# One multimodal layer on eight cores: the image stage's constant row in four column groups, w_eff without one shift, and more filler products

## The chip, the cores and the metric

The kernel runs on the eight NeuronCores of one Trainium2 chip, in one launch. Each core computes its own four of the 32 batch items and they exchange nothing. The time is the device time of the slowest core, in microseconds. A core has five engines with queues of their own: TensorE (PE; its weight loads are shown as PEld), VectorE (DVE), ScalarE (ACT), GpSimd (POOL) and SyncE (SP), which here starts the transfers.

## The reference

For every item an image of 3 x 96 x 96 gives 36 tokens, and 128 text tokens come from an embedding table, all of width D = 192. The text goes through L = 4 encoder layers; then the joined 164 tokens go through a state-space layer and a layer of slot experts.

```python
# image tokens: x and four copies shifted by one pixel, in patches of 16 x 16
tokens = patchify(concat([x, right, left, down, up]), 16)      # [32, 36, 3840]
h_img = layernorm(tokens) * gamma + beta
h_img = h_img @ W + b                                          # [32, 36, 192]
# text: embedding, then 4 layers of windowed attention (12 heads) and a GELU FFN
h = concat([h_img, text_encoder(x_txt)], axis=1)               # [32, 164, 192]
h = h + ssm(layernorm(h))                                      # 16 states a channel, scan over tokens
h = h + slot_experts(l2norm(layernorm(h)))                     # 8 experts x 4 slots
```

## The kernel before

The work on a core is three blocks one after the other: the image stage with the text embedding (patch_embedding), the text encoder (text_encoder) and the state-space layer with the slots (ssm_and_slots). Between blocks every engine waits for the others. Within a block each engine has its own written order, and semaphores tie them together.

**Image stage.** The five shifted copies are never built. The four items are two tiles of 72 rows (patches) by 972 pixels (an 18 x 18 x 3 window in nine chunks of 108). w5 holds the projection's weights for each of the five shifts, [108, 5 shifts, 9 chunks, 192]; g5 and b5 hold gamma and beta in the same places. The token is rstd times (centred pixels times w_eff) plus a constant row, where w_eff = sum over shifts of g5 x w5, and the constant row = sum over shifts and chunks of b5 times w5, plus b. TensorE spreads some rows, transposes both tiles (L1268), and ScalarE copies them (xT). Then TensorE computes the constant row: for each of the five shifts five filler products (keep_busy, L1252, 128 x 512 in fp16, whose output nobody reads), a wait for that shift's transfer, and nine fp32 products (L1277) with a column of b5 broadcast to all 128 output rows, so that every partition gets the row. The bias product (L1279) and four fillers follow, then for each chunk, once VectorE has finished it, two products of the patches (L1285), one a tile. w_eff's first shift is made by ScalarE (L1225), the other four by 36 steps of VectorE (L1186), after the text embedding's work. ScalarE then waits for the first attention weights and converts them (L143 to L146), VectorE makes their low halves (first_attn_low), copies the constant row (L1194), and writes the tokens (L1199, two steps). SyncE starts all transfers in order: pixels, small rows, w5 by shift, then attention weights once they are zeroed, FFN weights and the rest. The image rows are sent back by SP in the next block (place_image).

**Text encoder.** Layer l handles the items g = 4l to 4l + 3 in an order written out by hand in the block of TensorE. Projections, scores in key-major form, the products with v (L454, whose outputs are 32 partitions in one of four column groups) and the FFN. Before scores_by_key TensorE waits for shifts that POOL makes (L959) from maxima that VectorE takes (L784). keep_busy(l, n) waits until the last key copy of the layer is done (s_ke at 4(l + 1)) and issues n fillers into bank 5 (L513). In the last layer fillers stand around ffn2(g + 3) and around front.to_channels, the transposes (L1498 to L1501) with which the third block's first input is made.

**The tail.** After the scan the third block ends with the work on the last pair of items: transposes, logits (L1664, L1665), factor rows (L1672), back_x for the pair before (L1749, L1750: sixteen records of 32 columns), back_token_logits (L1727), tail_d_transposed (L1680), fillers (L1610), back_x for the last pair, tail_c_transposed (L1688), the experts (L1696, ScalarE's GELU, L1703), the copy y_slots (L2152), and the outputs, which are stored one by one.

The lines that the change touches in the tail:

```python
for s in range(2):
    for m, (lo, hi) in enumerate(((0, P), (P, D))):
        nc.tensor.matmul(out, zn_t[:, s, lo:hi], d_tok[:, s, :], start=True, stop=False)
        last = nc.tensor.matmul(out, zn_i[:, s, lo:hi], d_tok[0:N_IMG, 2 + s, :], start=False, stop=True)
```

## Time and profile before

| | us |
|---|---|
| median of three runs | 423.41 |
| lowest and highest of them | 423.18, 425.99 |
| the profiled execution | 422.31 |
| its span on core 7, the slowest | 420.0 |
| the other cores' spans | 413.3 to 416.2 |
| text begins (first L344), core 7 | 50.33 |
| the copy y_slots (L2152), core 7 | 414.16 |

A row of the timeline gives the start and the duration from the span's start, the engine, the line of the kernel, the operation, the output and the inputs, the shape and type (for a product also rows * columns of the array) and the count that was merged into it; brackets at its end give the idle time of the engine before it and what ended it. An fp32 product is two records, a transpose one. PEclk is the clock that TensorE was granted, as a share of 2.4 GHz.

### The profile page before, as it was taken

To read this page: it belongs to the slowest core of one execution; us is meant where nothing else is said; L and a number is where in the kernel's file an instruction comes from. 1 tells how busy PE (TensorE), PEld (TensorE's weight loads), DVE (VectorE), ACT (ScalarE), POOL (GpSimd) and SP (SyncE) were. 2 spreads that over 40 slices of the span, in tenths; PEclk is the share of its full clock that TensorE was granted. 3 is DMA by queue.
4 is the path that set the end of the run, shared out by engine and by line. 5 is a ranking of instruction groups with operands and counts; after the bars stand their busy time and mean duration, and the time that the engine had idled before them with its cause. 6 is when DMAs were issued, how large, how long until landed. Compare 5 with 4: busy or idle time off the path is not lost. (4 is left out here: it accounts for less than half of the span.)

```text
span 420.0 us, 10631 instructions; the slowest of 8 cores (413.3 to 420.0 us)
## 1 busy us (share of the span) xinstructions
PE 357.0 (85%) x4083; PEld 263.1 (63%) x4083; DVE 335.1 (80%) x811; ACT 232.5 (55%) x506; POOL 169.0 (40%) x193
## 2 busy tenths in 40 slices
PE   1799878997889887899887998778798999699995
PEld 0388665867767677767686776756465555365463
DVE  3589553868798788788797887889999998999852
ACT  1611245957868768489487664865754522343141
POOL 4420016442156522444522645226265875375200
PEclk9999986999999999899999999999999999999976
DMA  6988245754530375501707002100000000000001
GB/s 107 184 212 192 69 128 143 173 152 118 114 47 4 99 189 106 130 2 37 213 2 144 15 5 59 39 2 1 2 1 2 1 2 0 0 2 0 2 0 50
DMA packets 17705, 28.83 MB, mean 69 GB/s; under 512 B 3208, under 2 KB 11761, under 8 KB 17656
## 3 DMA queue, kind: packets, MB, share of 16 engines
q1 hardware_dynamic: 17272, 27.65, 27.2%
q0 software_dynamic: 192, 0.39, 1.4%
q8 instruction: 33, 0.54, 0.5%
q14 instruction: 16, 0.13, 0.1%
q10 hardware_dynamic: 192, 0.11, 0.1%
HBM read 27.53 MB, written 0.50 MB: 67 GB/s over the span
## 5 line engine op out<-in xcount | busy, mean ns | idle before, releaser
L959 POOL TENSOR_TENSOR shift<-key_bias,neg_max 128x384 bf16<-128x384 bf16 x64 | 55.5, 896 | 51.0 <-DVE neg_max L784 51.0
L2251 POOL TENSOR_TENSOR y<-y,cstate 128x328 f32<-128x328 f32 x47 | 57.8, 1230 | 43.2 <-DVE cstate L2189 43.0
L1940 ACT ACTIVATE decay<-dt,a_neg 128x326 f32<-128x326 f32 x48 | 27.0, 565 | 47.6 <-DVE state L2181 46.0
L1603 PE MATMUL bank<-u,wC 128*128 128x328 f16 (+1 forms) x240 | 41.6, 304 | 9.5 <-DVE cstate L2189 8.3
L2181 DVE TENSOR_TENSOR_SCAN state<-decay,inp 128x328 f32<-128x328 f32 x48 | 42.3, 882 | 0.3
L1603 PE MATMUL bank<-u,wB 128*128 128x328 f16 (+1 forms) x240 | 41.4, 302 | 0.0
L1603 PEld LDWEIGHTS bank<-u,wC 128*128 128x128 f16 (+1 forms) x240 | 21.1, 97 | 26.6 <-DVE cstate L2189 17.4
L626 ACT ACTIVATE probsT<-txt_scores 128x768 f32<-128x768 f32 x32 | 26.0, 811 | 19.0 <-PE txt_scores L429 18.2
L784 DVE TENSOR_REDUCE neg_max<-txt_scores 128x6 f32<-128x768 f32 x32 | 29.2, 946 | 4.1 <-PE txt_scores L412 4.1
L1603 PEld LDWEIGHTS bank<-u,wB 128*128 128x128 f16 (+1 forms) x240 | 23.0, 97 | 12.0 <-issue 1.7
L944 POOL TENSOR_TENSOR rstd<-var_eps,half 128x1 f32<-128x1 f32 x16 | 10.4, 653 | 49.6 <-DVE var_eps L754 49.6
L487 PE MATMUL txt_scores<-xT,w 128*128 128x128 f16 (+1 forms) x360 | 23.1, 220 | 5.3 <-DVE xT L720 5.3
L487 PEld LDWEIGHTS txt_scores<-xT,w 128*128 128x128 f16 (+1 forms) x360 | 21.0, 98 | 7.2 <-DVE xT L720 7.2
L2170 DVE TENSOR_TENSOR inp<-bank,dtu 128x328 f32<-128x328 f32 x48 | 22.6, 472 | 3.0 <-PE bank L1603 2.9
L423 PE MATMUL txt_scores<-ident_bf,shift 128*128 128x128 bf16 x192 | 18.3, 219 | 7.2 <-POOL shift L959 7.2
L2189 DVE TENSOR_TENSOR cstate<-bank,state 128x328 f32<-128x328 f32 x48 | 23.2, 483 | 0.2
L598 ACT CAST xT<-txt_bank 128x128 f16<-128x128 f32 x32 | 8.4, 264 | 26.6 <-PE txt_bank L345 26.5
L454 PE MATMUL txt_bank<-probsT,v_sb 128*32 128x128 f32 x384 | 20.9, 286 | 0.0
L388 PE MATMUL txt_bank<-xT,w_qkv 128*128 128x128 f16 (+1 forms) x240 | 18.4, 235 | 2.7 <-DVE xT L720 2.7
L505 PE MATMUL txt_bank<-w,fT 128*128 128x192 f16 x198 | 18.1, 246 | 2.8 <-DVE fT L799 2.8
L935 POOL TENSOR_TENSOR rstd<-var_eps,half 128x1 f32<-128x1 f32 x16 | 9.6, 599 | 25.9 <-DVE var_eps L754 25.9
L799 DVE TENSOR_TENSOR fT<-fT 128x512 f16<-128x512 f32 (+1 forms) x32 | 19.5, 647 | 0.0
(344 smaller groups left out, 923.6 us busy)
## 6 DMA issues: line engine op xcount, KB each, us to landing
tok_w<-in_tok_w SPq DMA_DIRECT2D x5, 729.0 KB
w_qkv_raw<-in_wqkv SPq DMA_DIRECT2D x10, 240.0 KB
w_raw<-in_w SPq DMA_DIRECT2D x12, 192.0 KB
w_raw<-in_w SPq DMA_DIRECT2D x4, 576.0 KB
stage<-in_wB SPq DMA_DIRECT2D x12, 192.0 KB
stage<-in_wC SPq DMA_DIRECT2D x12, 192.0 KB
w_qkv_raw<-in_wqkv SPq DMA_DIRECT2D x4, 480.0 KB
w_raw<-in_w SPq DMA_DIRECT2D x4, 384.0 KB
```

The costliest lines, as they stand in the source:

```text
L454: last = nc.tensor.matmul(out, ones_v[:, at] if sums else v_sb[:, g % 2, pair, at], probsT[:, r, i, :], start=False, stop=(odd == 1), skip ...
L487: last = nc.tensor.matmul(out, w1[0:rows, a, c * P:(c + 1) * P], xT16[0:rows, w % 2, b, :], start=(k == 0), stop=(k == len(PASSES) - 1))
L626: nc.scalar.activation(probsT[:, r0:r0 + 2].rearrange("p r i s -> p r (i s)"), score[:, r0:r0 + 2, 0:3 * S], ACT.Exp).then_inc(s_exp, 1)
L784: nc.vector.tensor_reduce(neg_max[:, r0:r0 + 2, :], score[:, r0:r0 + 2, 0:3 * S].rearrange("p r (i s) -> p r i s", i=3), AX.X, ALU.max, ne ...
L799: nc.vector.tensor_tensor(fT16[:, w % 2, 1, lo:hi], fT[:, w % 2, lo:hi], fT16[:, w % 2, 0, lo:hi], ALU.subtract).then_inc(f_fl, 1)
L959: nc.gpsimd.tensor_tensor(shift[:, r], key_bias[:, g % B:g % B + 1, :].to_broadcast([P, 3, S]), neg_max[:, r].unsqueeze(2).to_broadcast([P ...
L1603: last = nc.tensor.matmul(bank[:, 0:W2T], w[0:r, a, n * P:(n + 1) * P], u16[0:r, j, b, :], start=(k == 0), stop=(k == len(PASSES) - 1))
L1940: nc.scalar.activation(decay[:, n % 2, :, 1:], dt[:, j, segment(n)].rearrange("p (s t) -> p s t", s=2)[:, :, 1:], ACT.Exp, scale=a_neg[:, ...
L2170: nc.vector.tensor_tensor(inp[:, n % 2, :], pb[n % 2][:, 0:W2T], dtu[:, j, segment(n)], ALU.mult).then_inc(s_in, 1)
L2181: nc.vector.tensor_tensor_scan(state[:, n % 2, :], decay[:, n % 2].rearrange("p a t -> p (a t)"), inp[:, n % 2, :], 0.0, ALU.mult, ALU.add ...
L2189: nc.vector.tensor_tensor(cstate[:, n % 2, :], pb[2 + n % 2][:, 0:W2T], state[:, n % 2, :], ALU.mult).then_inc(s_cs, 1)
L2251: nc.gpsimd.tensor_tensor(total, total, cstate[:, n % 2, :], ALU.add).then_inc(s_acc, 1)
```

## The change

In the image stage ScalarE also multiplies the second shift's weights by gamma, into a buffer of its own (w_one), and VectorE sums only the shifts 0, 2, 3 and 4 into w_eff. TensorE multiplies the patches by w_one too, into the same accumulators (18 more products), between the constant row's second and third shift. The constant row's 45 products get 32 output rows each instead of 128, and go in turn to four column groups of the array (partitions 0, 32, 64 and 96 of the bank), so that each group holds a part of the sum. VectorE copies the parts (const_parts); one product with a matrix of 1/32 adds the groups and spreads the sum over all partitions, the bias product follows it, and VectorE copies the result. The four fillers ahead of the patch products go. Fillers are added: eight in the first text layer ahead of scores_by_key(0, 0), for which keep_busy gets a parameter for the number of key copies it waits for; six and two at the end of the last layer; in the tail three in each back_x and two ahead of tail_d_transposed.

```diff
--- before.py
+++ after.py
@@ -506,9 +506,9 @@
                                                     start=(c + a + b == 0), stop=(c == NF - 1 and a == 1))
                     last.then_inc(f_2, 1)
 
-                def keep_busy(l, n):
-
-                    pe.wait_ge(s_ke, B * (l + 1))
+                def keep_busy(l, n, copied=B):
+
+                    pe.wait_ge(s_ke, B * l + copied)
                     for _ in range(n):
                         nc.tensor.matmul(bank[5][:], weights.qkv[:, l % 2, 0, 0:P], weights.qkv[:, l % 2, 0, 0:512], start=True, stop=True)
 
@@ -533,6 +533,8 @@
                     if l:
                         ffn2(g - 1)
                     attn_x_transposed(g + 2)
+                    if l == 0:
+                        keep_busy(l, 8, 2)
                     scores_by_key(g, 0)
                     scores_by_key(g, 2)
                     for u in range(B - 1):
@@ -575,10 +577,10 @@
                     else:
                         keep_busy(l, 4)
                         ffn2(g + 3)
-                        keep_busy(l, 5)
+                        keep_busy(l, 11)
                         pe.wait_ge(f_g, 2 * (g + 2) + 2)
                         front.to_channels(pe, 0, bank[3], bank[4])
-                        keep_busy(l, 2)
+                        keep_busy(l, 4)
 
             @block.scalar
             def _(act):
@@ -1074,6 +1076,7 @@
         pos = sb("pos", [P, D])
         emb_stats, emb_mv = sb("emb_stats", [P, B, 6]), sb("emb_mv", [P, B, 2])
         emb_var, emb_rstd = sb("emb_var", [P, B]), sb("emb_rstd", [P, B])
+        w_one, const_parts, group_share = sb("tok_w_one", [CH, NCH, D]), sb("tok_const_parts", [P, D]), sb("tok_group_share", [P, 1])
         s_mask, s_dve = sem("rows_loaded"), sem("txt_dve_steps")
         s_band, s_key = sem("band_made"), sem("key_row_made")
         s_spread, s_mult = sem("rows_spread"), sem("tok_mult_copied")
@@ -1119,6 +1122,7 @@
                 nc.vector.memset(ones[:], 1.0)
                 nc.vector.memset(ones_bf[:], 1.0)
                 nc.vector.memset(warm[:], 1.0)
+                nc.vector.memset(group_share[:], 1.0 / 32)
                 nc.vector.memset(half[:], -0.5)
                 nc.vector.memset(weights.w1_raw[:, 2], 0.0)
                 nc.vector.memset(weights.qkv_raw[:, 2], 0.0)
@@ -1179,7 +1183,7 @@
                 nc.vector.tensor_tensor(H[:], H[:], over(tb[7][:, 0:D]), ALU.mult).then_inc(s_dve, 1)
                 dve.wait_ge(s_dve, 5)
                 nc.vector.tensor_tensor(H[:], H[:], over(tb[7][:, D:2 * D]), ALU.add).then_inc(f_h, B)
-                for s in range(1, 5):
+                for s in range(2, 5):
                     dve.wait_ge(s_w5[s], 16)
                     dve.wait_ge(s_gw, s)
                     for c in range(NCH):
@@ -1188,11 +1192,13 @@
                             last.then_inc(s_gw, 1)
                     if s < 4:
                         last.then_inc(s_gw, 1)
+                dve.wait_ge(s_cp, 1)
+                nc.vector.tensor_copy(const_parts[:], tb[5][:, 0:D]).then_inc(s_const, 1)
                 weights.first_attn_low(dve, 0)
                 weights.first_attn_low(dve, 1)
-                dve.wait_ge(s_cp, 1)
-                nc.vector.tensor_copy(const_rows[:], tb[5][:, 0:D]).then_inc(s_const, 1)
-                dve.wait_ge(s_const, 1)
+                dve.wait_ge(s_cp, 2)
+                nc.vector.tensor_copy(const_rows[:], tb[5][:, D:2 * D]).then_inc(s_const, 1)
+                dve.wait_ge(s_const, 2)
                 for k in range(N_TILES):
                     dve.wait_ge(s_mm, k + 1)
                     dve.wait_ge(s_rs, k + 1)
@@ -1221,9 +1227,11 @@
                 nc.scalar.copy(consts["ident_h"][:], ident[:])
                 act.wait_ge(s_w, 80)
                 act.wait_ge(s_w5[0], 16)
-                for c in range(NCH):
-                    last = nc.scalar.mul(w_eff[:, c, :], w5[:, 0, c, :], g5[:, 0, c:c + 1])
-                last.then_inc(s_gw, 1)
+                for shift, w in ((0, w_eff), (1, w_one)):
+                    act.wait_ge(s_w5[shift], 16)
+                    for c in range(NCH):
+                        last = nc.scalar.mul(w[:, c, :], w5[:, shift, c, :], g5[:, shift, c:c + 1])
+                    last.then_inc(s_gw, 1)
                 act.wait_ge(s_zero, 1)
                 weights.first_attn_high(act)
 
@@ -1270,21 +1278,39 @@
                             last.then_inc(s_T, 1)
                 pe.wait_ge(s_w, 80)
                 pe.wait_ge(s_xT, 3 * N_TILES)
-                for i in range(5 * NCH):
-                    if i % NCH == 0:
-                        keep_busy(5)
-                        pe.wait_ge(s_w5[i // NCH], 16)
-                    nc.tensor.matmul(tb[5][:, 0:D], b5[:, i // NCH, i % NCH:i % NCH + 1].to_broadcast([CH, P]), w5[:, i // NCH, i % NCH, :],
-                                     start=(i == 0), stop=False)
-                nc.tensor.matmul(tb[5][:, 0:D], ones[0:1, :], b_row[:], start=False, stop=True).then_inc(s_cp, 1)
-                keep_busy(4)
-                for c in range(NCH):
-
-                    pe.wait_ge(s_gw, 4 + c + 1)
-                    for k in range(N_TILES):
-                        last = nc.tensor.matmul(tb[3 + k][0:R, 0:D], xT[:, k, c, :], w_eff[:, c, :], start=(c == 0), stop=(c == NCH - 1))
-                        if c == NCH - 1:
-                            last.then_inc(s_mm, 1)
+                def constant_row(shift):
+
+                    for c in range(NCH):
+                        i = shift * NCH + c
+                        group = slice(32 * (i % 4), 32 * (i % 4) + 32)
+                        last = nc.tensor.matmul(tb[5][group, 0:D], b5[:, shift, c:c + 1].to_broadcast([CH, 32]), w5[:, shift, c, :],
+                                                start=(i < 4), stop=(i >= 5 * NCH - 4), skip_group_check=True)
+                    return last
+
+                def patch_products(w, first, last_w):
+                    for c in range(NCH):
+                        if last_w:
+                            pe.wait_ge(s_gw, 4 + c + 1)
+                        for k in range(N_TILES):
+                            last = nc.tensor.matmul(tb[3 + k][0:R, 0:D], xT[:, k, c, :], w[:, c, :], start=(first and c == 0),
+                                                    stop=(last_w and c == NCH - 1))
+                            if last_w and c == NCH - 1:
+                                last.then_inc(s_mm, 1)
+
+                for shift in range(4):
+                    keep_busy(5)
+                    pe.wait_ge(s_w5[shift], 16)
+                    constant_row(shift)
+                    if shift == 1:
+                        pe.wait_ge(s_gw, 2)
+                        patch_products(w_one, True, False)
+                keep_busy(5)
+                pe.wait_ge(s_w5[4], 16)
+                constant_row(4).then_inc(s_cp, 1)
+                patch_products(w_eff, False, True)
+                pe.wait_ge(s_const, 1)
+                nc.tensor.matmul(tb[5][:, D:2 * D], group_share[:].to_broadcast([P, P]), const_parts[:], start=True, stop=False)
+                nc.tensor.matmul(tb[5][:, D:2 * D], ones[0:1, :], b_row[:], start=False, stop=True).then_inc(s_cp, 1)
         return place_image
 
 
@@ -1748,6 +1774,8 @@
                                 out = pb[1][0:hi - lo, m * 2 * SLOTS + s * SLOTS:m * 2 * SLOTS + (s + 1) * SLOTS]
                                 nc.tensor.matmul(out, zn_t[:, s, lo:hi], d_tok[:, s, :], start=True, stop=False)
                                 last = nc.tensor.matmul(out, zn_i[:, s, lo:hi], d_tok[0:N_IMG, 2 + s, :], start=False, stop=True)
+                                if s + m < 2:
+                                    keep_busy(pb[3], 1)
                         last.then_inc(K["x"], 1)
 
                     def scan_steps(j, first, last_pair):
@@ -1797,6 +1825,7 @@
                     tail_factor_rows(NPAIR - 1)
                     back_x(NPAIR - 2)
                     back_token_logits(NPAIR - 1)
+                    keep_busy(pb[3], 2)
                     tail_d_transposed(NPAIR - 1)
                     keep_busy(pb[3], 2)
                     back_x(NPAIR - 1)
```

## Rows read from the trace of the kernel before

**Rows 1.** The page's first line.

```profile
span 420.0 us, 10631 instructions; the slowest of 8 cores (413.3 to 420.0 us)
```

**Rows 2.** The timeline of core 7, the image stage.

```profile
19.12 2.29 PE L1252 MATMUL tok_bank<-tok_warm 128*128 128x512 f16 x5 [0.58 <-ACT tok_xT L1216]
...
19.46 3.22 ACT L1225 ACTIVATE tok_w_eff<-tok_w,tok_g 108x192 f32<-108x192 f32 x9
...
21.21 4.92 PE L1277 MATMUL tok_bank<-tok_w,tok_b 108*128 108x192 f32 x18
...
25.96 1.24 PE L1252 MATMUL tok_bank<-tok_warm 128*128 128x512 f16 x5
...
27.04 3.09 PE L1277 MATMUL tok_bank<-tok_w,tok_b 108*128 108x192 f32 x18
...
30.29 12.52 DVE L1186 SCALAR_TENSOR_TENSOR tok_w_eff<-tok_w,tok_g,tok_w_eff 108x192 f32<-108x192 f32 x36
...
40.38 1.00 ACT L143 ACTIVATE w_qkv<-w_qkv_raw 128x960 f16<-128x960 f32 x1 [17.70 <-DMA w_qkv_raw<-in_wqkv]
...
42.09 0.59 PE L1279 MATMUL tok_bank<-tok_b,tok_ones 1*128 1x192 f32 x2
...
43.48 6.02 PE L1285 MATMUL tok_bank<-tok_w_eff,tok_xT 108*72 108x192 f32 x36
...
49.28 0.74 DVE L1199 SCALAR_TENSOR_TENSOR tok_out<-tok_bank,tok_rstd,tok_const 72x192 f32<-72x192 f32 x2 [4.06 <-issue]
...
50.33 0.30 PE L344 MATMUL txt_bank<-ident,H 128*128 128x128 f32 x1 [0.84 <-PEq L1092]
```

**Rows 3.** Windows, core 7: length, busy time and records of each engine, PEclk, DMA.

```profile
52.20:55.60 3.40, 3.40 (x35) 3.40 (x34) 1.65 (x3) 0.66 (x2) 0.00 (x0) 0.50 0.32 73
65.90:72.70 6.80, 6.65 (x86) 4.33 (x81) 1.97 (x3) 3.85 (x7) 3.83 (x5) 0.50 0.68 185
403.80:414.00 10.20, 9.83 (x41) 7.43 (x41) 3.09 (x18) 4.64 (x16) 0.00 (x0) 0.50 0.01 2
```

**Rows 4.** Windows, core 0, the tail.

```profile
396.80:407.00 10.20, 10.04 (x45) 7.67 (x45) 3.79 (x20) 5.07 (x18) 0.00 (x0) 0.50 0.00 0
```

**Rows 5.** The timeline of core 7, the first scores_by_key.

```profile
62.91 0.33 PE L423 MATMUL txt_scores<-ident_bf,shift 128*128 128x128 bf16 x3 [1.95 <-POOL shift L959]
```

**Rows 6.** The timeline of core 7, the tail.

```profile
400.99 0.41 PE L1749 MATMUL bank<-d_tok,zn_t 128*128 128x32 f32 x2
...
403.26 0.43 PE L1727 MATMUL bank<-ident,logits_s 32*128 32x32 f32 x4
...
404.17 0.63 PE L1680 MATMUL bank<-ident,dexp 32*128 32x32 f32 x4 [0.48 <-DVE dexp L2121]
...
405.56 0.57 PE L1749 MATMUL bank<-d_tok,zn_t 128*128 128x32 f32 x2
...
409.15 0.84 PE L1688 MATMUL bank<-ident,cexp 128*32 128x128 f32 x4
...
409.91 2.07 PE L1696 MATMUL bank<-xt,wd 128*128 128x128 f32 x8
...
414.16 0.36 DVE L2152 COPY y_slots<-bank 128x192 f32<-128x192 f32 x1 [6.83 <-PE bank L1703]
```

**Rows 7.** The timeline of core 7, attention's products in column groups.

```profile
77.73 0.27 PE L442 MATMUL txt_bank<-pad_row,ones_row 1*128 1x256 bf16 x1
...
77.93 0.65 PE L454 MATMUL txt_bank<-probsT,v_sb 128*32 128x128 f32 x16
...
79.17 0.28 PE L454 MATMUL txt_bank<-probsT,ones_v 128*32 128x128 f32 x2
```

**Rows 8.** The timeline of core 7, the end of text.

```profile
280.96 0.30 PE L1498 MATMUL txt_scores<-ident,w_qkv_raw 128*128 128x128 f32 x1 [1.47 <-ACT w_qkv_raw L1485]
...
282.10 0.59 PE L513 MATMUL txt_bank<-w_qkv 128*128 128x512 f16 x2
...
282.62 0.42 ACT L1492 COPY w_qkv_raw<-txt_bank 64x328 f32<-64x328 f32 x1
```

## The prediction

> **What bounds the kernel now.** The page's first line comes first: the eight cores span 413.3 to 420.0 us, and the time is that of the slowest, core 7 [rows 1]. The profiled execution took 422.31 us against that span of 420.0, so 2.31 us lie around it; the median of the three runs is 423.41, 1.10 above the profiled one. The sum below is made on the profiled core 7 and then moved to the median by that 1.10.
>
> The timeline of the image stage is read next [rows 2]. The reader is to see two chains there. TensorE's begins at 19.12 with five fillers, goes five times through "five fillers, nine products of the constant row" (the second time 25.96 and 27.04, the last ends before the bias product at 42.09), and then runs the 18 products of the patches with the summed weights, 43.48 to 49.50. VectorE's is the 36 steps of w_eff from 30.29 to 42.81. TensorE's chain ends last; two L1199 steps and the change of block follow, and text begins at 50.33. ScalarE stands idle for 17.70 us before 40.38.
>
> The third view is the granted clock [rows 3, 4]. Core 7 is granted half (1.2 GHz) in 52.2 to 55.6, 65.9 to 72.7 and 403.8 to 414.0, core 0 in 396.8 to 407.0. Ahead of 65.9 TensorE had an idle gap of 1.95 us [rows 5], ahead of 403.8 a run of products of 32 columns [rows 6]. In the last stretch TensorE is on the path: from the d transposes at 404.17 on its instructions follow one another, with ScalarE's GELU in between, to y_slots at 414.16.
>
> **The image stage.** Fillers first: five at 19.12 take 2.09 us to the first product at 21.21, 0.42 each, which is 512 columns at 1.2 GHz; five at 25.96 take 1.08, 0.216 each, 2.4 GHz [rows 2]. Nine products of the constant row take 29.97 less 27.04, 2.93 us, 0.326 each, where 29.97 is 27.04 plus the same 4.01 us period that the five rows keep (25.96 to 42.09 is four periods of 4.01 and 0.09).
>
> The new form of these products, 32 output columns in one of four column groups, is not in this stage, but the same form runs in attention: 48 records, 24 fp32 products of 128 columns, from 77.93 to 79.45 [rows 7] (the first sixteen and the last two of them). That is 0.063 each, for 192 columns 0.095, and 0.86 for nine instead of 2.93 (1.7 at 1.2 GHz). Bounds: 0.73, a quarter of the wide products' time, and 2.93, no gain.
>
> Added are ScalarE's nine multiplications for w_one, as long as the nine at 19.46, 3.22 us, into its idle 17.70. They can begin at 22.68 if the second shift of w5 has landed; the trace has no landing time, but TensorE used it at 27.04, so they end between 25.90 and 30.26. Also added are 18 patch products of 6.02, one fp32 product for the group sum, and the bias product is moved to the end. Removed are nine VectorE steps (12.52/36 x 9 = 3.13) and four fillers behind the bias product.
>
> The sum with w5 in time: 19.12 + 2.09 + 1.7 (row 0) + 2.09 + 0.9 (row 1; before, too, the clock rose in this stretch, row 0 took 4.92 us against 3.09) = 25.9, when w_one is ready too. Then 6.02 to 31.9, three times 1.08 + 0.86 to 37.7, and 6.02 to 43.8. VectorE starts the last shift at 30.29 + 6.26 = 36.55 and ends it at 39.68, so each chunk is there before TensorE needs it. The group sum and bias, 2 x 0.33, give 44.4; the copy of the constant, taken as one L1199 step, 0.37, 44.8; two L1199 steps 0.74 and the block change 0.31, 45.9. Before it was 50.33: 4.4 us less. The waits added stand in front of nothing else: VectorE's first_attn_low, two steps behind ScalarE's conversions from 40.38, ends near 44, ahead of the constant's second copy; the copy of the parts stands before it and waits only for row 4, done at 37.7. SP's and POOL's queues are not passed by any moved step; SP's output of the image rows starts earlier by the same amount.
>
> If w5 lands as late as it can, everything behind w_one moves by 4.36 and the gain is zero; if the clock falls in that wait and 3.4 us of products (the shortest low stretch in rows 3) run at 1.2 GHz, another 1.7 is lost. So the bounds are -4.4 and +1.7. I take -3.3, the near end with w5 one quarter of its uncertainty late, since TensorE never waited for a shift of w5 in the trace.
>
> The Trainium skill speaks against part of this. "TensorEngine Tiling (Array Packing)", Key Properties, says that a change between tiling modes drains TensorE, and the change switches ten times between full fillers and groups. The trace shows the first group product starting at 77.93, before the full-width one of 77.73 has ended at 78.00 [rows 7], so I add nothing. "TensorE: Matmul & The Clock Gate", Measured speedup vs the span model, gives 2.38 times for three column tiles; an estimate from that is 1.23 for nine products, 0.4 more per row and 1.1 more on the sum's last three rows; rows 7 disagree.
>
> **The text filler, layer 0.** Eight fillers, 8 x 0.216 = 1.73, go into the idle 1.95 ahead of 62.91 [rows 5]; they wait for the second k copy. What is queued behind them is scores_by_key, which waits for POOL's shifts until 62.91 anyway: 0.2 us of cover is left. At 1.2 GHz they would take 3.4, 1.4 too long. What they can give: the low stretch 65.9 to 72.7 is 6.8 us, TensorE busy 6.65 of it [rows 3]; if it vanished, at most half, 3.4, is won, and less because its first half waits for POOL and ScalarE: 2.4. But after the fillers the same sparse work as before follows, so a fall may just come later, in dense work, and 3.4 us of that at 1.2 GHz cost 1.7. Bounds -2.4 and +3.1 (1.4 + 1.7); I take 0.
>
> **The end of text.** Six more fillers, 1.30, stand in the idle 1.47 ahead of the transposes at 280.96; the wait for ScalarE's rows hides them, with 0.17 to spare. Two more behind the pair at 282.10 move TensorE's last end from 282.69 to 283.12, while ScalarE's copy ends at 283.04 and the block cannot change sooner [rows 8]. Cost 0.1; at 1.2 GHz 0.8 more; a gain is excluded, as TensorE waits there for ScalarE anyway.
>
> **The tail.** Eight fillers are added: three inside each back_x and two ahead of tail_d_transposed. On core 7 the first back_x, at 2.4 GHz, takes 400.99 to 403.26, 2.27 us; the second, at 1.2 GHz, 405.56 to 409.15, 3.59 [rows 6]. With the clock kept at 2.4: the token transposes begin at 403.26 + 0.65 and take 0.43, to 404.34; two fillers to 404.77; the d transposes (before at 404.17, after an idle 0.48 for VectorE) and the two old fillers, 0.43 each, to 405.63, against 405.56 before: +0.1. Then back_x is 2.27 + 0.65 = 2.92 instead of 3.59, -0.7. The c transposes, 0.84, lose 0.2, as four small ones took 0.43 at 403.26 and 0.63 at 404.17. The four L1696 products halve from 2.07, -1.0. Of the 2.2 from there to y_slots (fillers, ScalarE's GELU, two L1703 products) I count 0.4, as ScalarE's part stays. Together -2.2. If the clock falls all the same, eight fillers of 0.42 less the idle 0.48 are +2.9. I take -1.9: the added fillers stand both ahead of 403.8 and in the stretch behind it, and core 0's low stretch [rows 4] lies at the same place of its own tail; 0.3 is kept for a core on which a part stays low.
>
> **Sum.** -3.3 + 0 + 0.1 - 1.9 = -5.1. On the profiled execution 422.3 becomes 417.2, on the median 423.4 becomes **418.3**. A measurement of this kernel tells about 1% (4.2 us) from no change: the line is at 419.2.
>
> **Rivals.**
> (a) The wait for w_one takes the place of the row products. ScalarE can't start the second conversion before its shift lands, TensorE idles, and the image stage gains 0.7 only. For it: nothing in the trace shows the shift there at 22.68. Against it: TensorE never waited for one. Total -0.7 + 0.1 - 1.9 = -2.5: 420.9.
> (b) The tail's clock falls anyway, the fillers cost 2.9. For it: the low stretch of both cores begins in this part [rows 4, 6], and three fillers a group are few. Total -3.3 + 0.1 + 2.9 = -0.3: 423.1.
> (c) The other side: the column groups do not run side by side here (or each switch to the full fillers costs what they win). Rows keep 2.93, and the 6.02 of w_one come on top: 29.97 + 6.02 + 3 x 4.01 + 6.02 = 54.0, and 2.1 behind it, 56.1, +5.8; with the tail -1.9 and 0.1 it is +4.0: 427.4. It decides from 1.9 us a row on, where the image's gain is gone. Rows 7 speak against it.
> (d) The text filler does more than I count and the low stretch of layer 0 goes: -2.4 more, 415.9. For it: the idle gap is filled; against: the sparse work behind.
>
> **How the numbers follow.** Forecast 0.47, (a) 0.20, (b) 0.16, (c) 0.07, (d) 0.10. All near ends together are -4.4 - 2.4 + 0.1 - 2.2 = -8.9, 414.5; the far side is (b) with a little of the text filler's cost, 423.8; (c) is left outside with part of the extremes. Range 414.0 to 423.8. Faster by over 1%: forecast, (d) and nothing of (a), 0.57. Within 1%: (a), most of (b), 0.34. Slower: (c) and the worst of (b), 0.09.
>
> **What would show it.** Right: nine L1277-like products in under 1 us; w_one's products starting near 26 on the slowest core; text beginning 3 to 4 us earlier; granted clock 1.00 in most of the ten us before y_slots; the second back_x near 2.9. Wrong: TensorE idle ahead of w_one's products beyond 28; constant rows over 1.5 us each; back_x over 4 us with the clock at half; in text a low stretch that begins later and covers the dense products.

## The result and the profile after

The changed kernel takes 424.89 us (median of 42 runs), the kernel before in the same sessions 423.85. The ratio is 1.0046, 95% interval 1.0025 to 1.0066; it leaves out executions in which the cores of a die had a lower clock, and so is not the quotient of these two medians. The change is slower by 0.5%, inside the 1% that I called no change, and not the 418.3 us that I forecast. It also lies above the range (423.8).

The profiled execution is a long one, 428.38 us (its cores span 420.2 us in the mean, those of all the runs that the ratio uses 418.3). Its page begins:

```profile
span 426.0 us, 10748 instructions; the slowest of 8 cores (416.7 to 426.0 us)
```

Before, the cores spanned 413.3 to 420.0 [rows 1]. So core 7 is not enough. For each of the eight cores I took the start of text, the first addition of attention, the first bn_stats (VectorE's first step of block three), the first and the last yg (the gated output of the scan, behind whose last step the tail begins), and y_slots, and averaged over the cores:

| mean of 8 cores, profiled execution | before, us | after, us |
|---|---|---|
| start of text | 48.6 | 46.9 |
| from there to the first attention addition | 25.6 | 26.1 |
| to the first bn_stats of block three | 195.6 | 195.9 |
| to the first yg | 70.7 | 72.8 |
| to the last yg | 48.9 | 49.6 |
| to y_slots | 20.3 | 22.9 |
| to the end | 5.8 | 6.1 |
| span | 415.5 | 420.2 |

The image stage won 1.7 us. The four steps from there to the last yg lost 3.5, the tail 2.6 and the outputs 0.3: +4.7 in this execution, which is more than the change costs on average (about 1 us of mean span over all the runs).

First the image stage of core 7, in its timeline, where TensorE's and ScalarE's lines stand together; it answers to [rows 2]:

```profile
19.60 2.09 PE L1286 MATMUL tok_bank<-tok_w,tok_b 108*32 108x192 f32 x18
...
23.88 3.22 ACT L1233 ACTIVATE tok_w_one<-tok_w,tok_g 108x192 f32<-108x192 f32 x9 [2.93 <-DMA tok_w<-in_tok_w]
...
23.90 1.16 PE L1286 MATMUL tok_bank<-tok_w,tok_b 108*32 108x192 f32 x18 [1.03 <-DMA tok_w<-in_tok_w]
...
27.15 7.75 PE L1295 MATMUL tok_bank<-tok_w_one,tok_xT 108*72 108x192 f32 x36 [2.09 <-ACT tok_w_one L1233]
...
35.91 1.16 PE L1286 MATMUL tok_bank<-tok_w,tok_b 108*32 108x192 f32 x18
...
38.19 1.16 PE L1286 MATMUL tok_bank<-tok_w,tok_b 108*32 108x192 f32 x18
...
41.56 6.07 PE L1295 MATMUL tok_bank<-tok_w_eff,tok_xT 108*72 108x192 f32 x36
...
49.96 0.30 PE L344 MATMUL txt_bank<-ident,H 128*128 128x128 f32 x1 [1.49 <-PEq L1095]
```

The column groups work: a row with its fillers has a period of 2.28 us (35.91 to 38.19) where it had 4.01. But ScalarE stood still 2.93 us for the second shift of w5, which landed at 23.88; TensorE waited 1.03 for it and then 2.09 for w_one. Just behind these waits, at 28.3, the clock fell: w_one's products took 7.75 here and 6.07 on the other seven cores. And the last bracket has grown from 0.84 [rows 2] to 1.49: the group sum and the bias product now come after the patch products, and VectorE's copy of the constant waits for them. Core 6 had no late shift and began text at 45.56, near the 45.9 of my sum with w5 in time.

The windows of core 7 and of core 0 (length, busy time of PE, PEld, DVE, ACT, POOL, PEclk, DMA share, GB/s) answer to [rows 3, 4]:

```profile
28.30:31.70 3.40, 3.40 (x13) 2.62 (x12) 3.29 (x7) 0.00 (x0) 0.00 (x0) 0.51 0.85 207
52.20:55.60 3.40, 3.40 (x36) 3.19 (x33) 1.27 (x3) 0.85 (x3) 0.00 (x0) 0.50 0.44 129
65.90:72.70 6.80, 6.32 (x85) 4.83 (x85) 2.30 (x4) 3.48 (x7) 3.25 (x5) 0.50 0.83 199
287.80:294.60 6.80, 6.80 (x16) 4.29 (x17) 4.74 (x11) 3.04 (x7) 1.70 (x4) 0.50 0.00 0
369.70:373.10 3.40, 3.40 (x15) 1.82 (x13) 2.64 (x5) 1.52 (x5) 2.30 (x2) 0.50 0.00 0
407.20:420.90 13.70, 13.68 (x58) 8.94 (x58) 3.32 (x18) 5.04 (x18) 0.00 (x0) 0.50 0.00 0
```

```profile
49.10:52.50 3.40, 3.40 (x38) 3.40 (x35) 1.48 (x3) 0.66 (x2) 0.00 (x0) 0.50 0.32 65
...
284.60:291.40 6.80, 6.80 (x14) 4.14 (x13) 4.16 (x10) 3.21 (x7) 0.45 (x1) 0.50 0.00 0
400.70:414.30 13.60, 13.58 (x56) 8.92 (x60) 3.51 (x19) 5.07 (x18) 0.00 (x0) 0.50 0.00 0
```

The half clock is now also at the start of text (before, core 7 alone of the eight had that stretch), it lasts 3.4 to 6.8 us in the projections of block three, where the step from bn_stats to the first yg is 71.8 to 73.4 us on the eight cores (70.7 on all of them before), and the tail's is 13.7 long instead of 10.2. The tail of core 7 [rows 6]:

```profile
404.08 0.41 PE L1775 MATMUL bank<-d_tok,zn_t 128*128 128x32 f32 x2
...
407.11 0.57 PE L1753 MATMUL bank<-ident,logits_s 32*128 32x32 f32 x4
...
409.97 0.47 PE L1775 MATMUL bank<-d_tok,zn_t 128*128 128x32 f32 x2
...
414.81 0.84 PE L1714 MATMUL bank<-ident,cexp 128*32 128x128 f32 x4
415.58 2.08 PE L1722 MATMUL bank<-xt,wd 128*128 128x128 f32 x8
...
419.82 0.36 DVE L2181 COPY y_slots<-bank 128x192 f32<-128x192 f32 x1 [8.37 <-PE bank L1729]
```

The first back_x takes 3.03 us at 2.4 GHz, near the forecast (2.92). The second takes 4.84 where 2.92 was forecast: 3.59 before, plus three fillers at half clock. The products behind it, 2.08, are as long as before (2.07).

### The profile page after: what moved, and what is told of

Read it like the earlier page. It is cut to its first block and busy times, and to the rows that moved or that the text cites. A ratio compares the mean times of both kernels' runs of the same rounds, so it can differ in the third digit from the quotient of the medians.

```text
span 426.0 us, 10748 instructions; the slowest of 8 cores (416.7 to 426.0 us)
## 1 busy us (share of the span) xinstructions
PE 365.1 (86%) x4141; PEld 259.7 (61%) x4141; DVE 333.2 (78%) x804; ACT 235.8 (55%) x515; POOL 168.6 (40%) x193
## 5 line engine op out<-in xcount | busy, mean ns | idle before, releaser
L1629 PE MATMUL bank<-u,wB 128*128 128x328 f16 (+1 forms) x240 | 42.4, 308 | 0.0
L946 POOL TENSOR_TENSOR rstd<-var_eps,half 128x1 f32<-128x1 f32 x16 | 10.4, 653 | 48.7 <-DVE var_eps L756 48.7
L600 ACT CAST xT<-txt_bank 128x128 f16<-128x128 f32 x32 | 8.4, 264 | 28.3 <-PE txt_bank L345 28.2
L388 PE MATMUL txt_bank<-xT,w_qkv 128*128 128x128 f16 (+1 forms) x240 | 17.4, 228 | 3.1 <-DVE xT L722 3.1
```

The source lines that it names most:

```text
L1629: last = nc.tensor.matmul(bank[:, 0:W2T], w[0:r, a, n * P:(n + 1) * P], u16[0:r, j, b, :], start=(k == 0), stop=(k == len(PASSES) - 1))
```

## The experiments

Two theories were set against each other in each run. "Mean span" below is the mean over the eight cores and over the runs that the ratio uses, less that of the kernel before in the same session, with the standard error that I work out from the scatter of the runs; it averages eight times as many spans as the time, which is the slowest core's.

| run | ratio (95%) | mean span, us |
|---|---|---|
| e1 image stage only | 1.0045 (1.0007 to 1.0082) | +0.15 ± 0.2 |
| e2 text filler only | 0.9994 (0.9966 to 1.0022) | -0.57 ± 0.25 |
| e3 end of text only | 0.9988 (0.9948 to 1.0028) | +0.96 ± 0.2 |
| e4 tail only | 1.0014 (0.9976 to 1.0052) | +2.33 ± 0.3 |
| e5 e1, w_one behind row 3 | 1.0042 (1.0005 to 1.0080) | +0.85 ± 0.3 |
| e6 e5 and fillers ahead of text | 1.0006 (0.9967 to 1.0045) | -1.06 ± 0.3 |
| e7 tail with five fillers fewer | 1.0017 (0.9984 to 1.0050) | +0.53 ± 0.4 |
| e8 tail with 32 fillers more | 1.0117 (1.0051 to 1.0182) | +5.19 ± 0.5 |
| e9 w_one behind row 2, fillers ahead of text | 0.9983 (0.9954 to 1.0012) | -1.65 ± 0.25 |
| e10 e9 without the fillers of rows 3 and 4 | 0.9902 (0.9872 to 0.9933) | -3.88 ± 0.3 |
| e11 e1 and fillers ahead of text | 0.9982 (0.9952 to 1.0012) | -0.80 ± 0.3 |
| e12 e9 and the text filler | 0.9943 (0.9914 to 0.9972) | -2.49 ± 0.3 |
| e13 e10 and the text filler | 0.9941 (0.9905 to 0.9978) | -4.39 ± 0.35 |
| e14 e13 and the end of text | 0.9892 (0.9837 to 0.9948) | -4.87 ± 0.4 |
| e15 e14 and the tail | 0.9937 (0.9903 to 0.9972) | -2.85 ± 0.3 |

**Each part alone (e1 to e4).** The kernel before, with one part of the change's diff.

> The kernel before with the image stage of the change alone (column groups, w_one added by TensorE); no filler is added anywhere. Theory A, from the profile of the changed kernel: the stage ends earlier by 0.4 (core 7, where the second shift of w5 landed late) to 4.2 us (core 1), but each core then has a stretch of 3.4 to 6.8 us at 1.2 GHz just where text begins, which gives 1 to 2 us back; the slowest of eight cores gains little: time ratio 0.995 to 1.002, text beginning at 45.5 to 50 us, one low stretch between 45 and 55 us on at least six cores. Theory B, the prediction's term: -3.3 us, ratio 0.992, no low stretch between 45 and 52 us.

The ratio came out above both. The mean span did not move, but the cores fell apart: five began text at 46.6 to 47.3, three (3, 4, 7) at 50.5 to 51.6, later than any core in the profile of before (50.3 at most), and the time is the slowest core's. On core 4 the second shift landed at 25.57. Six of the eight cores have the stretch at half clock at the start of text, as theory A has it (48.3 to 51.7 on core 0).

> The kernel before with only the eight fillers of layer 0 (they wait for the second copy of k). Theory A: they fill the gap that ended the high clock, so the 6.8 us at 1.2 GHz between 58 and 73 us are cut to 3.4 or go on most cores, and the step from the first text transpose to the first addition of attention (27.5 us on core 7, 24.8 to 25.9 on the others) gets 0.5 to 1.5 us shorter: ratio 0.996 to 0.999. Theory B, the prediction's term: nothing, ratio 1.000. Rival (d) of the prediction: -2.4 us, ratio 0.994. Rival by its far bound: the low stretch only moves into the dense products, +3.1, ratio 1.007.

The ratio can't tell A from B; its interval leaves out rival (d) and the far bound, and the mean span, -0.57, speaks for a small gain. In the profile five of the eight cores still have their 6.8 us at half clock, now from 62.5 to 63.8 on instead of 58.7 to 62.2 (the kernel before, cores 0 to 6), so that in part it only came later.

> The kernel before with only the eight fillers at the end of text (six ahead of the image rows' transposes, two behind them). Theory A, from the profile of the changed kernel, where 1.1 to 2.8 us were lost between the first bn_stats of block three (268 to 274 us) and the first yg: the clock falls for 3.4 to 6.8 us around 284 us instead of 3.4 around 278 and the fillers run at half, on the path: +2 us, ratio 1.005. Theory B, the prediction's term: +0.1 us, ratio 1.000. If the loss there belongs to the other parts of the change (the moved phase of the low stretches), this kernel shows B's number.

Neither: +0.96 on the mean core, nothing on the slowest (1.0050 lies outside the interval). The profile shows where: the step from bn_stats to the first yg is 70.8 us on six cores, 70.7 before, so the fillers themselves cost under 0.1. It is 73.2 on core 0 and 71.8 on core 6, which have half clock in the projections of block three from 285.3 and 285.5 on. Core 0 of e3, then of the kernel before:

```profile
285.30:292.10 6.80, 6.80 (x14) 4.08 (x13) 4.18 (x10) 3.18 (x7) 0.42 (x1) 0.50 0.00 0
```

```profile
285.30:292.10 6.80, 6.53 (x32) 4.16 (x31) 5.91 (x12) 5.83 (x14) 0.00 (x0) 1.00 0.01 2
```

In the changed kernel all eight cores have such a stretch. It isn't bound to these fillers alone: core 7 of e1 and core 4 of e4 have it without them.

> The kernel before with only the eight fillers of the tail (three in each back_x, two ahead of tail_d_transposed). Theory A, from the profile of the changed kernel (13.7 us at 1.2 GHz there instead of 10.2, last yg to y_slots 22.6 to 23.2 us instead of 20.2 to 20.5): the clock falls all the same and the fillers are paid in full: +2.5 us, ratio 1.006. Theory B, the prediction's term: the clock stays at 2.4 GHz, -1.9 us, ratio 0.9955, last yg to y_slots 18.3.

Last yg to y_slots took 22.9 us in the mean of the cores, 20.3 before, and the low stretch is 13.7 on seven of eight. Core 0 of e4, which answers to [rows 4]:

```profile
400.20:413.90 13.70, 13.68 (x60) 9.05 (x59) 3.46 (x19) 5.07 (x18) 0.00 (x0) 0.50 0.01 1
```

Theory B's 0.9955 is excluded. The full +2.9 of my rival (b) is there in the profile: 2.6, and 0.3 behind y_slots; over all the runs it is +2.33 of mean span.

**Where the image stage lost it (e5, e6).** In e5 the line `if shift == 1:` ahead of w_one's products becomes `if shift == 3:`.

> The image stage of the change alone, with the 18 products of w_one moved from behind row 1 to behind row 3, so that three rows and their fillers stand between the landing of the second shift of w5 and the first use of w_one. Theory A: the image stage gains nothing on the slowest core because TensorE waits there for the second shift (landed at 22.5 on core 0, 25.5 on core 4 of the run with the image stage alone) and then for ScalarE's nine steps, and is at 1.2 GHz afterwards. Then this order brings text of the late cores from 50.5 to 51.6 us to 47 to 48, the early ones stay at 46.6 to 47.3, the spread of the cores falls, and the ratio is 0.992 to 0.996 against before. Theory B (the loss is the stretch at 1.2 GHz that follows at the start of text, whatever w_one does): ratio 1.000 or above, low stretches at 48 to 55 us on nearly all cores.

Theory A fell: the ratio is 1.0042, late cores began text at 50.8 to 52.3, and six of the eight have the stretch at half clock at the start of text, as theory B has it. The trace tells why moving w_one did not help. The constant rows of core 6, then of core 0, in the timelines of e5:

```profile
24.14 1.16 PE L1284 MATMUL tok_bank<-tok_w,tok_b 108*32 108x192 f32 x18
...
28.21 1.16 PE L1284 MATMUL tok_bank<-tok_w,tok_b 108*32 108x192 f32 x18 [1.73 <-DMA tok_w<-in_tok_w]
...
32.99 1.16 PE L1284 MATMUL tok_bank<-tok_w,tok_b 108*32 108x192 f32 x18 [2.43 <-DMA tok_w<-in_tok_w]
...
34.08 7.75 PE L1293 MATMUL tok_bank<-tok_w_one,tok_xT 108*72 108x192 f32 x36
```

```profile
24.91 1.16 PE L1284 MATMUL tok_bank<-tok_w,tok_b 108*32 108x192 f32 x18
...
27.79 1.16 PE L1284 MATMUL tok_bank<-tok_w,tok_b 108*32 108x192 f32 x18 [0.53 <-DMA tok_w<-in_tok_w]
```

The third and the fourth shift landed at 28.2 and 33.0, 4.8 us apart, on core 6; the fourth was there at 27.8 on core 0. A shift is 729 KB. The windows of core 6, then of core 0, say what the transfers had:

```profile
10.00:15.00 5.00, 3.12 (x10) 1.22 (x10) 2.35 (x4) 2.79 (x4) 0.69 (x1) 1.00 0.93 149
15.00:20.00 5.00, 4.16 (x24) 2.09 (x23) 3.25 (x4) 4.45 (x16) 3.76 (x2) 1.00 0.96 158
...
28.00:33.00 5.00, 2.35 (x25) 1.05 (x25) 4.86 (x12) 0.00 (x0) 0.34 (x1) 1.00 0.84 165
```

```profile
10.00:15.00 5.00, 3.12 (x12) 1.46 (x11) 2.35 (x4) 3.06 (x4) 0.95 (x1) 1.00 0.98 245
15.00:20.00 5.00, 4.16 (x21) 2.00 (x23) 3.54 (x4) 4.46 (x17) 3.49 (x2) 1.00 0.88 209
```

The DMA engines are 0.84 to 0.98 busy on both, with 149 and 158 GB/s in the first ten of these microseconds on the late core and 245 and 209 on the early one. Why the cores differ isn't shown. 729 KB at 165 GB/s are 4.4 us. The old stage took a shift every 4.01 us and hid this; one that takes a shift every 2.3 is bound by it, so three rows in a row only wait. "HBM Reference" of the Trainium skill, Specifications (TRN2), gives about 358 GB/s a core; an estimate from that is 2.0 us a shift. The windows above, 149 to 245 GB/s, stay below it.

In e6 the diff is one more line, `keep_busy(4)` behind the bias product.

> As the kernel with w_one's products behind row 3, and four fillers (0.87 us at 2.4 GHz) behind the bias product, into the idle 1.49 us ahead of text's first transpose. Theory B: this gap is what lets the clock fall at 48 us on cores that had no such stretch before; with the fillers the stretch between 46 and 56 us goes on at least half of the cores and the step from the first text transpose to the first addition of attention goes from 26.8 back to 25.5 us in the mean: ratio 0.003 below that of the kernel without them. Theory A: they stand in idle time and change nothing, ratio within 0.001 of it.

Theory B held: no core has a half clock between 38 and 58 us, the step to the first addition is 25.5 in the mean (26.6 in e5), and the mean span is 1.9 us lower. The ratio is 0.0036 lower, which its intervals alone would not tell from nothing. The same window of core 0 in e1, then in e6, with the lines of e6's timeline that fill the gap:

```profile
48.30:51.70 3.40, 3.10 (x30) 3.07 (x30) 1.55 (x3) 0.65 (x2) 0.00 (x0) 0.51 0.29 59
```

```profile
48.30:51.70 3.40, 2.23 (x34) 1.73 (x31) 2.09 (x6) 1.75 (x6) 0.00 (x0) 1.00 0.51 171
```

```profile
44.16 1.04 PE L1258 MATMUL tok_bank<-tok_warm 128*128 128x512 f16 x4
45.71 0.30 PE L344 MATMUL txt_bank<-ident,H 128*128 128x128 f32 x1 [0.52 <-PEq L1093]
```

The gap of 1.49 is 0.52 and the clock stays. e1 had text's first transposes at 46.93, e6 at 45.71: the work in the window isn't quite the same. But six cores had the stretch in e5 and none has it in e6, whose code differs by the fillers alone.

**The tail (e7, e8).** e7 takes out the two fillers ahead of the second back_x, the two ahead of experts_y and the one ahead of outputs. e8 adds `keep_busy(pb[3], 4)` behind each pair of products in back_x.

> The kernel before without the last five fillers of its tail (two ahead of the second back_x, two ahead of experts_y, one ahead of outputs), all of which run at 1.2 GHz at 0.43 each. Theory A: the clock in the tail falls whatever stands there and fillers are a pure cost where they are on the path: the two ahead of back_x are (0.86 us), those in the GELU's wait are only in part: -0.9 to -1.7 us, ratio 0.996 to 0.998, last yg to y_slots 19.0 instead of 20.3, low stretch still 10.2 us. Theory B: they are what brings the clock back ahead of the outputs; without them the low stretch grows to 13.7 or goes to the end, and nothing is gained: ratio 1.000 to 1.003.

Theory B held. Last yg to y_slots is 20.2 instead of 20.3. The 0.86 us of the two fillers ahead of the second back_x are not won, because TensorE then waits there for VectorE's d_tok; core 0 of e7 begins it at 399.43, the kernel before at 399.30:

```profile
399.43 0.61 PE L1749 MATMUL bank<-d_tok,zn_t 128*128 128x32 f32 x2 [0.72 <-DVE d_tok L2160]
```

And the stretch at half clock goes on to the end on every core, so that the part behind y_slots takes 6.25 instead of 5.80. Core 0, the stretch behind the tail's products, in e7 and in the kernel before:

```profile
407.20:410.60 3.40, 2.35 (x18) 0.74 (x17) 1.74 (x7) 0.00 (x0) 0.00 (x0) 0.50 0.03 9
```

```profile
407.00:410.40 3.40, 1.81 (x20) 0.77 (x19) 2.16 (x8) 0.00 (x0) 0.00 (x0) 1.00 0.12 37
```

> The kernel before with four fillers behind every pair of products in both back_x (32 in all, where the change has three a back_x and two between). It asks whether the clock can be kept at all. If it can (the change has too few fillers): the low stretch of 10.2 us behind the last yg vanishes or is 3.4, a back_x takes 5.5 us at 2.4 GHz, and the tail gets 4 to 5 us longer (6.5 of fillers, 2 won back). If it cannot, a back_x takes over 8 us at 1.2 GHz and the tail gets 9 to 12 us longer.

The clock can be kept: between the last yg and y_slots six cores have no stretch at half clock and two have one of 3.4. Core 0 of e8, windows and timeline of the second back_x:

```profile
400.00:410.20 10.20, 9.46 (x57) 5.36 (x56) 3.17 (x18) 2.85 (x7) 0.00 (x0) 1.00 0.01 2
```

```profile
405.08 0.38 PE L1749 MATMUL bank<-d_tok,zn_t 128*128 128x32 f32 x2 [0.74 <-DVE d_tok L2164]
...
410.91 0.55 PE L1688 MATMUL bank<-ident,cexp 128*32 128x128 f32 x4
411.39 1.16 PE L1696 MATMUL bank<-xt,wd 128*128 128x128 f32 x8
```

The four L1696 products take 1.16 instead of 2.07, as I had counted. But the second back_x is 5.83 long, the first 5.95, and the tail is 4.6 us longer: too few fillers are paid at half clock, 32 of them cost more than the clock is worth. A number between 8 and 32 was not tried.

**Mending the image stage (e9 to e12).** e9 is `if shift == 2:` and the four fillers ahead of text. e10 also drops the fillers of rows 3 and 4:

```
 for shift in range(4):
-    keep_busy(5)
+    if shift < 3:
+        keep_busy(5)
...
-keep_busy(5)
 pe.wait_ge(s_w5[4], 16)
```

e11 is e1 with only the four fillers ahead of text, e12 is e9 with the eight fillers of layer 0.

> The image stage of the change alone, w_one's products behind row 2, and the four fillers ahead of text. Theory A (the shifts of w5, 729 KB each, land every 4.3 to 4.7 us on the late cores, so that the image stage is bound there by its transfers and not by TensorE): in the run with w_one behind row 3, core 6 had its shifts at 24.0, 28.3 and 33.0. Here the 6.07 us of w_one lie over the landing of the fourth and fifth shift, the late cores begin text at 48 to 49 instead of 51.3 to 52.3, the early ones at 45.5 to 47 as before: mean span -1.0 to -1.5 and ratio 0.992 to 0.995 against the kernel before. Rival: the place of w_one does not matter; late cores again 50 to 52, ratio as with w_one behind row 3 and the same fillers, 1.000 plus or minus 0.003.

> As the kernel with w_one behind row 2 and fillers ahead of text, without the ten fillers ahead of rows 3 and 4 (2.16 us at 2.4 GHz). Theory A: on late cores the last products then start 2 us earlier, text at 46 to 47; on early cores TensorE waits for VectorE's last shift (first chunk near 37) instead and text comes at 45 to 46: ratio 0.989 to 0.993. Rival: without them TensorE's gap ahead of w_eff lets the clock fall in the 18 dense products (6.02 us become up to 9), which gives back 1.7 to 3 us: ratio 0.996 to 1.000.

> The image stage exactly as in the change (w_one behind row 1), with the four fillers ahead of text. It tells whether the fillers ahead of text are what matters, wherever w_one stands. Theory B (the gap ahead of text lets the clock fall): no stretch at 1.2 GHz between 46 and 56 us on any core, first text transpose to first addition of attention 25.5 us in the mean instead of 26.8, ratio 0.003 to 0.005 below that of the image stage alone (1.0045): 0.9995 to 1.0015. Theory A: the slowest core is still the one with the late second shift (text at 50.5 to 51.6), so it stays above the kernel with w_one behind row 2 by 0.004.

> As the kernel with w_one behind row 2 and fillers ahead of text, and the eight fillers of layer 0 of the change. They gave -0.57 us of mean span alone (ratio 0.9994). Theory: they add to the rest, since the fillers ahead of text and those of layer 0 fill two different gaps; no stretch at 1.2 GHz between 46 and 73 us on half of the cores, first text transpose to first addition 24.5 us in the mean, ratio 0.002 to 0.004 below the kernel without them. Rival: what is saved in layer 0 comes back as stretches at 105 to 110 or 278 to 286 us, as in the changed kernel, and the ratio is that of the kernel without them.

e11 against e1: the fillers ahead of text are worth 0.95 us of mean span and 0.006 of the ratio. The place of w_one: -0.80 behind row 1 (e11), -1.65 behind row 2 (e9), -1.06 behind row 3 (e6), the latest core at 50.8, 49.5 and 52.3. These differences are at most twice their error, and e11 and e9 have the same ratio, so that e11's theory A fell and the place of w_one alone is not shown to matter in the time. e9 stays short of its expectation in the time: in its profile the slowest is core 6, which began text at 46.3 but had 17.1 us at half clock from 276.4 on; that this is the reason in the other runs too isn't shown. e10 reaches its expectation, with 2.2 us of mean span less than e9 and text at 43.2 to 47.4. Core 0 of e10:

```profile
26.16 6.07 PE L1293 MATMUL tok_bank<-tok_w_one,tok_xT 108*72 108x192 f32 x36
32.16 1.16 PE L1284 MATMUL tok_bank<-tok_w,tok_b 108*32 108x192 f32 x18
33.51 1.16 PE L1284 MATMUL tok_bank<-tok_w,tok_b 108*32 108x192 f32 x18 [0.19 <-DMA tok_w<-in_tok_w]
35.41 6.07 PE L1293 MATMUL tok_bank<-tok_w_eff,tok_xT 108*72 108x192 f32 x36 [0.73 <-DVE tok_w_eff L1188]
...
43.81 0.30 PE L344 MATMUL txt_bank<-ident,H 128*128 128x128 f32 x1 [0.52 <-PEq L1093]
```

w_one's 6.07 us lie over the transfers, then TensorE meets the last shift (0.19) and VectorE (0.73) almost at once, without losing the clock. The late cores 1, 3 and 7 still wait 0.81 to 1.89 for the last shift. e12 speaks for the text filler: -0.84 of mean span against e9. But only core 3 has no half clock between 46 and 73 us (half of the cores were expected), the step to the first addition is 25.2 instead of the expected 24.5, and cores 5 and 6 have the stretches near 106 and 276 that its rival names.

**What is left of the other parts (e13 to e15).** The mended image stage of e10, and one part of the change after the other on top.

> Image stage with w_one behind row 2, no fillers ahead of rows 3 and 4, four fillers ahead of text, and the change's eight fillers of layer 0; nothing at the end of text or in the tail. Theory: the parts add: the kernel without the fillers of layer 0 had ratio 0.9902, and they gave 0.0040 beside the same stage with its row fillers and 0.0006 alone: 0.986 to 0.990. Rival: with text 1.7 us earlier the fillers stand against other gaps and give nothing or cost: 0.990 to 0.993.

> As the kernel with the mended image stage and the fillers of layer 0, plus the change's eight fillers at the end of text. Theory A: they cost about 1 us on every core, as alone (mean span +0.96), and this shows in the time: +0.0025 against the kernel without them. Theory B: they shorten the long stretches at 1.2 GHz that single cores had near 276 to 293 us (13.7 and 17.1 us, which cost 3 to 5.7 us), and the slowest core sets the time, so the mean span rises by 1 us and the ratio falls by 0.001 to 0.003; no stretch there is longer than 6.8 us.

> The whole change with only its image stage mended (w_one behind row 2, no fillers ahead of rows 3 and 4, four fillers ahead of text): the tail's eight fillers come on top of the kernel with all the text fillers. Theory A: they are paid in full here too, mean span +2.3 us, last yg to y_slots 22.9 us instead of 20.4, ratio +0.0055 against the kernel without them, near 0.994. Theory B (part of their cost in the changed kernel came from the phase that the late image stage gave): +0.002 or less.

The tail costs 2.0 us of mean span and 0.0045 of the ratio here too (e15 less e14), as theory A has it. e13's ratio, 0.9941, lies above both of its expectations, although its mean span is the lower by 0.5 us against e10. e14's mean span fell by 0.5 against e13, where both theories had it rise by 1. The two text parts are not told apart from nothing by the ratios, whose intervals overlap; in mean span each is -0.5 ± 0.5. e14 has no stretch over 6.8 us near 280, as its theory B has it, but seven of its eight cores have one of 3.4 to 6.8; e13 had one of 13.7 on a single core, and one profile each is no proof. e10 and e14 beat both kernels: 1.0 and 1.1% faster than the kernel before, which itself is 0.5% ahead of the changed one; e12, e13 and e15 are 0.6% faster than the kernel before.

## Why the prediction was wrong

Two steps failed: w5 in time, and the clock that was to be kept in the tail. The other points are smaller.

- **The constant row, 0.86 for nine.** Too small. It is 1.20 (the period 2.28 less 1.08 of fillers), 2.4 times faster than 2.93. The estimate of 1.23 from the Trainium skill ("TensorE: Matmul & The Clock Gate", Measured speedup vs the span model) was nearer, and I had put [rows 7] above it. That is 1.0 us over three rows. The pace of the groups was not the mistake. In e10 the rows 3 and 4 have nothing between them; core 2:

```profile
33.28 1.82 PE L1284 MATMUL tok_bank<-tok_w,tok_b 108*32 108x192 f32 x36
```

The second nine products add only 0.66 to the 1.16 of a single row. What I left out is what a row pays when it stands alone. Its 18 records start four at a time, 0.16 us apart, but nine products don't divide by four, and the last two records start alone, 0.16 each. And about 0.1 us lies on either side between the row and the fillers, where I had added nothing for the change of mode.
- **w5 in time, -3.3.** The first step that failed. I bounded the wait rightly (0 to 4.36) and then took a quarter of it "since TensorE never waited for a shift of w5 in the trace". The old stage took one shift every 4.01 us; that it never waited says only that they came no slower than that. The third and fourth shift of e5's late core landed 4.8 us apart. On core 7 of the changed kernel the clock fell just behind the waits for the second shift and w_one, and w_one's 6.07 became 7.75: the 1.7 that I had only in the bound. Alone the part is worth +0.15 us of mean span and +1.9 us in the time. Rival (a) was the case on the slowest core.
- **The gap ahead of text.** The clock in it is not in the sum at all. I added 0.66 for two more products and 0.37 for a copy there, and never asked what the clock does in the gap that they widen. In mean span it cost 0.95 us behind row 1 (e1, e11) and 1.9 behind row 3 (e5, e6).
- **Layer 0, 0.** Inside its bounds: -0.57. The fillers are hidden, as the timeline of core 7 in the changed kernel shows against the 1.95 of [rows 5]:

```profile
60.48 1.90 PE L513 MATMUL txt_bank<-w_qkv 128*128 128x512 f16 x8
62.33 0.33 PE L423 MATMUL txt_scores<-ident_bf,shift 128*128 128x128 bf16 x3
```

- **End of text, +0.1.** Right for the fillers themselves, under 0.1 where the clock stays (e3), but mean span is +0.96: I had nothing in the sum for half clock in the block behind them. In the changed kernel it comes on all eight cores there and costs 1.1 to 2.7 us of the step to the first yg. Whether these fillers bring it isn't shown: alone they have it on two cores of eight (e3).
- **The tail, -1.9.** The second step that failed, and in mean span the larger one. It is +2.6 in the profile and +2.33 alone (e4). The clock fell at the same distance behind the last yg (10.1 us before, 10.4 after, core 7), and of the added fillers only the three of the first back_x lie ahead of the fall, from 404.75 on; rival (b)'s 2.9 was paid. e8 confirms what a kept clock gives back for the L1696 products (0.9 of the 1.0); e4 that eight fillers don't keep it. The sum had a smaller fault too: it let the second back_x begin 0.86 behind the start of the d transposes, but VectorE's d_tok comes only 1.4 (e7) to 1.7 us (e8) behind it.
- **One core of one execution.** The sum was made on core 7, slowest in the profile. Which core is slowest changes from run to run, and a part that leaves the mean alone and spreads the cores makes the kernel slower: e1.

The parts alone add up to +2.9 us of mean span, and the changed kernel has 418.3 us where the kernel before had 417.0 to 417.7 in the later sessions, about 1.0 more. So they don't seem to add. Stretches of 3.4 to 17 us at half clock come and go near 107, 165, 280 and 366 us, and I haven't found a rule for them. That stays open, and with it part of the end of text.

## What to carry to other kernels

A stage that never waits for a transfer tells an upper bound of its period, no more: before TensorE's part is cut, divide the bytes by the GB/s of the windows on the slowest and the quickest core, and lay the new work over the transfers that will then be late. Count each idle gap ahead of thin work as a clock question, and fill it where it is idle anyway; inside a chain on the path a few fillers cost double and save nothing. On eight cores compare the mean of all spans beside the slowest, since they answer different questions.

## What the hardware showed that I had not expected

- Cores of one program had 149 and 158 against 245 and 209 GB/s in the same microseconds of their own spans, both with the DMA engines 0.88 to 0.98 busy.
- With a gap of 1.49 us ahead of text all eight cores of the changed kernel were at 1.2 GHz at its start, and six of eight in e1 and in e5; with 0.52 none of the eight in e6, nor in e9 to e15; with 0.84 one in the kernel before and none to three in e2, e3, e4, e7 and e8, which have the same image stage.
- The fillers of the tail that seem useless at half clock (e7) stand in waits and cost little, and with them the output part behind has 3.4 us at full clock that it doesn't have without them.
- Nine products over four column groups take 1.16 us by themselves, and nine more right behind them 0.66 (e10).
